# Half-width third norm behind key sums, 512-column row items, a rounded joint Hadamard, a halved last quad

**Profiler page.** The page is one execution under the profiler, slowest core; times in us unless marked ns, Lnnn a source line. Parts: engine busy times, 40 slices in busy tenths (PEclk is TensorE's granted clock), DMA queues, the critical chain, the costliest instruction groups (busy, mean ns, idle before and its releaser), DMA issues.

```text
span 195.1 us, 3884 instructions; the slowest of 8 cores (193.3 to 195.1 us)
## 1 busy us (share of the span) xinstructions
PE 186.0 (95%) x1566; PEld 155.1 (80%) x1566; DVE 138.0 (71%) x259; ACT 97.7 (50%) x212; POOL 24.0 (12%) x42
## 2 busy tenths in 40 slices
PE   7699999999998999999999899999999999999992
PEld 7599879977776766777776598999999999886771
DVE  0276459149479789789989895999697569979301
ACT  2352573656977946397569141285355025913000
POOL 2001600001650640082001100200000000000000
PEclk9998889999999999999999998999999999999999
DMA  5999966989980050230500292601565330000101
GB/s 88 304 296 254 320 145 174 190 166 330 205 312 24 0 193 25 66 152 13 205 3 3 82 234 118 215 2 41 177 215 194 93 146 0 0 3 0 47 0 47
DMA packets 9692, 24.81 MB, mean 127 GB/s; under 512 B 1839, under 2 KB 3119, under 8 KB 9676
## 3 DMA queue, kind: packets, MB, share of 16 engines
q1 hardware_dynamic: 9676, 24.58, 43.6%
HBM read 24.11 MB, written 0.46 MB: 126 GB/s over the span
## 4 chain that ended last, share of the span: by engine, by line
PE 73%; DVE 17%; DMA 4%; ACT 2%; issue 2%; POOL 1%
PE bank L91 19%; PE bank L93 19%; PE bank L92 18%; DVE slot_lo L907 5%; DMA raw<-in_xk 4%; PE bank L494 2%; DVE fly L1070 2%; PE bank L467 2%; DVE fly L1069 2%; DVE work L965 2%; PE bank L569 2%; PE bank L565 2%; PE bank L505 1%; PE bank L511 1%; PE bank L475 1%
## 5 line engine op out<-in xcount | busy, mean ns | idle before, releaser
L907 DVE TENSOR_TENSOR slot_lo<-raw,slot_hi 128x1024 fp32r<-128x1024 f32 (+3 forms) x48 | 51.4, 1107 | 16.3 <-ACT slot_hi L723 16.1
L723 ACT ACTIVATE slot_hi<-raw 128x1024 fp32r<-128x1024 f32 (+3 forms) x48 | 44.2, 972 | 12.2 <-DMA raw<-in_xk 7.6
L91 PE MATMUL bank<-slot_hi,xt_hi 128*112 128x256 f32 (+1 forms) x96 | 33.2, 346 | 0.7 <-DVE xt_lo L954 0.7
L93 PE MATMUL bank<-slot_hi,xt_lo 128*112 128x256 f32 (+1 forms) x96 | 30.8, 321 | 0.0
L92 PE MATMUL bank<-slot_lo,xt_hi 128*112 128x256 f32 (+1 forms) x96 | 30.8, 321 | 0.0
L91 PE MATMUL bank<-xt_hi,slot_hi 128*128 128x224 f32 x96 | 27.6, 287 | 0.1
L93 PE MATMUL bank<-xt_hi,slot_lo 128*128 128x224 f32 x96 | 26.4, 275 | 0.0
L92 PE MATMUL bank<-xt_lo,slot_hi 128*128 128x224 f32 x96 | 26.2, 273 | 0.0
L91 PE MATMUL bank<-slot_hi 128*128 128x376 f32 (+1 forms) x56 | 22.4, 401 | 2.1 <-DVE slot_lo L907 2.1
L92 PE MATMUL bank<-slot_lo,slot_hi 128*128 128x376 f32 (+1 forms) x56 | 20.8, 371 | 0.0
L93 PE MATMUL bank<-slot_hi,slot_lo 128*128 128x376 f32 (+1 forms) x56 | 20.7, 370 | 0.0
(11 more groups left out here) (117 smaller groups left out, 308.7 us busy)
## 6 DMA issues: line engine op xcount, KB each, us to landing
raw<-in_f SPq DMA_DIRECT2D x16, 512.0 KB, 5.1
raw<-in_g SPq DMA_DIRECT2D x8, 512.0 KB, 4.8
raw<-in_xk SPq DMA_DIRECT2D x4, 256.0 KB, 7.8
raw<-in_xv SPq DMA_DIRECT2D x2, 512.0 KB, 11.0
raw<-in_wq SPq DMA_DIRECT2D x2, 512.0 KB, 13.2
raw<-in_wk SPq DMA_DIRECT2D x2, 512.0 KB, 13.5
raw<-in_wv SPq DMA_DIRECT2D x2, 512.0 KB, 16.1
raw<-in_wo SPq DMA_DIRECT2D x8, 128.0 KB, 5.7
```

Of the source, the lines that this page charges most:

```text
L91: pe.matmul(out, w[0], m[0], start=start, stop=False, skip_group_check=skip)
L93: return pe.matmul(out, w[1], m[0], start=False, stop=stop, skip_group_check=skip)
L723: act.activation(hi, raw, ACT.Copy).then_inc(slot_hi[SLOT[name]], 1)
L907: dve.tensor_tensor(lo, raw, f32(hi), ALU.subtract).then_inc(slot_lo[SLOT[name]], 1)
```

**Old kernel.**

| what | before |
|---|---|
| time, median of 3 (range) | 197.33 us (196.99 to 197.72) |
| profiled execution, its own time | 197.21 us |
| span of the slowest core (of all) | 195.1 us (193.3 to 195.1) |
| TensorE matmul busy | 186.0 us (95%), 1566 instructions |
| VectorE busy | 138.0 us (71%) |
| ScalarE busy | 97.7 us (50%) |
| GpSimd busy | 24.0 us (12%) |
| granted TensorE clock, slowest core | 0.984 |
| chain that ended last | PE 73%, DVE 17%, DMA 4%, ACT 2%, issue 2%, POOL 1% |

**Computes.**

```python
x = x + self_attn(layernorm(x))                 # 16 heads of 32, q/k/v folded by Wdown, Wup, then Wo
h = layernorm(x)
p = softmax(clip(where(mask, q(h) @ k(ctx).T / sqrt(32), -10000), -50, 50))
d = clip(residual_scale, 0, 0.3) * ((p @ v(ctx)) @ Wo.T + bo)
x = x + layernorm(d) * gamma + beta
h = layernorm(x)                                # the "third norm"
hidden = fwht(silu(h @ W1.T) * (h @ W3.T))      # 2048 wide, scaled by 1/sqrt(2048)
x = x + hidden @ W2.T
```

**Modification.** Five things are edited. (1) The last key sums run before the transposes of row 0's third norm, and that norm, its transposes, its hi copy and its lo subtraction go in two halves of 256 channels, the second half in another bank. (2) A row item's gate and up, each 256 columns, become one matmul of 512 columns per pass, whose moving operand is two runs of 256. (3) The joint Hadamard takes float32r operands: ScalarE rounds the hidden values to a hi part, GpSimd subtracts the lo part, and TensorE makes two passes. (4) Row 1's last down quad goes in two halves of columns into two banks, with an add and a store for each. (5) At the self output weight VectorE forms the lo part of the attention outputs ahead of the second half's split.

```diff
+HALVES = slice(0, D // 2), slice(D // 2, D)
...
-        had = sb("had", [P, P])
+        had = sb("had", [P, P], F32R)
+        had_raw = over("had_raw", "had", [P, P])
...
+        def chunk_runs(c):
+            return [part[:].rearrange("p (w c d) -> p c w d", w=2, c=KC) for part in slots[SLOT[f"f{c}"]]]
...                                                            # sync engine
-            for j in range(NB):
-                sp.wait_ge(s["out_ready"], j + 1)
-                sp.dma_start(dram["out"][j], x[:, j]).then_inc(s["out_done"], 16)
+            sp.wait_ge(s["out_ready"], 1)
+            sp.dma_start(dram["out"][0], x[:, 0]).then_inc(s["out_done"], 16)
+            for n, r in enumerate(HALVES):
+                sp.wait_ge(s["out_ready"], n + 2)
+                sp.dma_start(dram["out"][1][:, r], x[:, 1, r]).then_inc(s["out_done"], 16)
...                                                            # GpSimd, at its end for p = 4 to 7
+            def joint_lo(p):
+                pool.wait_ge(s["hj_hi"], p - 3)
+                if p >= 6:
+                    pool.wait_ge(s["hd_ready"], p - 1)
+                pool.tensor_tensor(hj_lo[p % 2], hj[p % 2], f32(hj_hi[p % 2]), ALU.subtract).then_inc(s["hj_lo"], 1)
...                                                            # TensorE
+            def transpose_third(half, out):
+                if half:
+                    pe.wait_ge(s["xn_done"], 2 * NB + 1)
+                else:
+                    pe.wait_ge(s["xn_half"], 1)
+                for c in (2 * half, 2 * half + 1):
+                    last = pe.transpose(out[:, c * T:(c + 1) * T], xn[:, 0, c * P:(c + 1) * P], ident[0:T, 0:T])
+                last.then_inc(s["xt_ready" if half else "xt_half"], 1)
...
+            def up_row(p, parts=range(KC)):
+                (j,), c = ITEMS[p]
...
+                out = bank[p % 4][0:T, :].rearrange("t (w d) -> t w d", w=2)
+                for kc in parts:
+                    if p == 0 and kc == 2:
+                        pe.wait_ge(s["xt_lo_done"], 5)
+                    last = three_pass(pe, out, both(xt, slice(None), kc, slice(j * T, (j + 1) * T)), both(chunk_runs(c), slice(None), kc),
+                                      kc == 0, kc == KC - 1)
-                        for kc in range(KC):
-                            last = three_pass(pe, bank[p % 4][0:T, part * HC:(part + 1) * HC], both(xt, slice(None), kc, slice(j * T, (j + 1) * T)),
-                                              both(w, slice(None), kc), kc == 0, kc == KC - 1)
...                                                            # hadamard(p) of a joint item
-                    pe.wait_ge(s["rhf_done"], p + 1)
+                    pe.wait_ge(s["hj_hi"], p - 3)
                     pe.wait_ge(s["near_step"], 2 * (p - 1))
-                    pe.matmul(bank[4 + p % 2][:, 0:2 * PT], had[:], hj[p % 2], start=True, stop=True).then_inc(s["hd_ready"], 1)
+                    pe.matmul(bank[4 + p % 2][:, 0:2 * PT], had[:], hj_hi[p % 2], start=True, stop=False)
+                    pe.wait_ge(s["hj_lo"], p - 3)
+                    pe.matmul(bank[4 + p % 2][:, 0:2 * PT], had[:], hj_lo[p % 2], start=False, stop=True).then_inc(s["hd_ready"], 1)
...                                                            # down(j, quad)
+                ending = quad == QUADS[-1]
+                for r, out in ((HALVES[0], bank[7]), (HALVES[1], bank[0])) if j and ending else ((slice(0, D), bank[6 + j]),):
...
-            transpose_x(2, 0, out_bank(0, 1))
-            cross_attend(NB * KT - 1)
-            pe.wait_ge(s["had_in"], 16)
+            key_sums(NB * KT - 1)
+            transpose_third(0, out_bank(0, 1))
             pe.wait_ge(s["cexp_done"], HQ * NB * KT)
-            pe.wait_ge(s["xt_lo_done"], 5)
+            transpose_third(1, bank[3])
+            weighted(NB * KT - 1)
+            pe.wait_ge(s["had_done"], 1)
+            pe.wait_ge(s["xt_lo_half"], 1)
...                                                            # ScalarE, and VectorE's apply_third, x_lo_third alike
+            def x_hi_third(half, src):
...
+                c = slice(2 * half, 2 * half + 2)
+                act.activation(xt[0][:, c, 0:T], src[:, 2 * half * T:2 * (half + 1) * T].rearrange("p (c t) -> p c t", c=2),
+                               ACT.Copy).then_inc(s["xt_hi_done" if half else "xt_hi_half"], 1)
...
+            def joint_hi(p):
+                act.wait_ge(s["rhf_done"], p + 1)
+                if p >= 6:
+                    act.wait_ge(s["hd_ready"], p - 1)
+                act.activation(hj_hi[p % 2], hj[p % 2], ACT.Copy).then_inc(s["hj_hi"], 1)
...
+            split_hi("xo", 1)
+            act.wait_ge(s["had_in"], 16)
+            act.activation(had[:], had_raw[:], ACT.Copy).then_inc(s["had_done"], 1)
...                                                            # ScalarE's loop over items
                     turned(p - 1)
+                if p not in TURNED:
+                    joint_hi(p)
                 if p >= 2 and p - 2 in TURNED:
...                                                            # VectorE
+            outputs_lo(0)
             split_lo("wo", 1)
-            outputs_lo(0)
...
-            apply(2, 0)
+            apply_third(0)
+            apply_third(1)
             context_values(1, 2, out_bank(0, 0))
-            x_lo(2, 0, out_bank(0, 1))
+            x_lo_third(0, out_bank(0, 1))
+            x_lo_third(1, bank[3])
...
             for j in range(NB):
                 add_ffn(j)
+            add_ending()
```

More of the change, by code:

```diff
@@ L97, in both @@
     return [part[index] for part in pair]
-SEMS = ("padded consts_done ident_in fold_in fold_placed had_in bk_in small_in bo_hi bo_done share_done gamma_done yvar_done bv_in norm_in bo_in "
-        "stats_done aggr_done veps_done rstd_done xn_done xt_ready xt_hi_done xt_lo_done "
+SEMS = ("padded consts_done ident_in fold_in fold_placed had_in had_done hj_hi hj_lo bk_in small_in bo_hi bo_done share_done gamma_done yvar_done bv_in norm_in bo_in "
+        "stats_done aggr_done veps_done rstd_done xn_done xt_ready xt_hi_done xt_lo_done xn_half xt_half xt_hi_half xt_lo_half "
         "folds_ready folds_done q_ready qraw_done qf_ready q_done k_ready k_done v_ready v_done "
@@ L197, in build @@
         hj = [work[:, 896 + n * 448:896 + (n + 1) * 448] for n in range(2)]
+        hj_parts = over("hj_parts", "work", [P, 2, 2, 2 * PT], F32R, skip=3264)
+        hj_hi, hj_lo = ([hj_parts[:, part, n] for n in range(2)] for part in range(2))
         rows_h = [work[0:T, 1792 + n * HC:1792 + (n + 1) * HC] for n in range(4)]
@@ L272, in _ @@
             sp.dma_start(bo_raw[:], dram["bo"].to_broadcast([P, D])).then_inc(s["bo_in"], 16)
-            sp.dma_start(had[:], dram["had"]).then_inc(s["had_in"], 16)
+            sp.dma_start(had_raw[:], dram["had"]).then_inc(s["had_in"], 16)
             sp.wait_ge(s["k_ready"], 2)
@@ L296, in _ @@
                 load(f"g{n}")
-            for j in range(NB):
-                sp.wait_ge(s["out_ready"], j + 1)
-                sp.dma_start(dram["out"][j], x[:, j]).then_inc(s["out_done"], 16)
-            sp.wait_ge(s["out_done"], 16 * NB)
+            sp.wait_ge(s["out_ready"], 1)
[3 more added lines that the diff above has]
+                sp.dma_start(dram["out"][1][:, r], x[:, 1, r]).then_inc(s["out_done"], 16)
+            sp.wait_ge(s["out_done"], 48)
         @block.gpsimd
@@ L362, in _ @@
                 inverse_deviation(2, j)
+            for p in range(len(ITEMS)):
+                if p not in TURNED:
+                    joint_lo(p)
         @block.tensor
@@ L497, in cross_scores, with key_sums @@
                             last.then_inc(s["cs_ready"], 1)
-            def cross_attend(s_):
+            def key_sums(s_):
                 j, kt = s_ // KT, s_ % KT
-                pe.wait_ge(s["cv_done"], s_ + 1)
                 for h in range(HQ):
@@ L507, in cross_attend, with weighted @@
                 last.then_inc(s["cz_ready"], 1)
+            def weighted(s_):
+                j, kt = s_ // KT, s_ % KT
+                pe.wait_ge(s["cv_done"], s_ + 1)
                 for mt in range(KC):
@@ L514, in cross_attend @@
                 last.then_inc(s["cav_ready"], 1)
+            def cross_attend(s_):
+                key_sums(s_)
+                weighted(s_)
             def cross_output(j):
@@ L525, in cross_output @@
                 pe.matmul(out, share[:], bo[:], start=False, stop=True).then_inc(s["y2_ready"], 1)
-            def up(p, which=(0, 1)):
-                rows_, c = ITEMS[p]
-                for part in which:
-                    split_ready(f"f{c}", part)
[L532 to L537, removed]
-                            for kc in range(KC):
[L539 to L546, removed]
-                        for kc in range(KC):
-                            last = three_pass(pe, bank[p % 4][0:T, part * HC:(part + 1) * HC], both(xt, slice(None), kc, slice(j * T, (j + 1) * T)),
```

(91 more changed lines are left out.)

**Estimate beforehand.** TensorE, busy 95% of the span, was taken to bound the kernel where the change acts. Gains of 0.3 + 1.4 + 0.6 + 0.5 + 0.3 = 3.1 us off 197.33 gave 194.2 us, range 193.2 to 195.9.

**Effect.** The kernel now needs 1.1% less time.

The changed kernel takes 195.0 us, the median of its runs, against 197.22 us for the kernel before in the same comparison. The ratio is 0.9887 with a 95% interval of 0.9849 to 0.9925: 1.1% faster, 2.2 us. One of its six executions took 204.78 us, with the cores of one die at a lower clock, and the ratio leaves it out. The forecast was 194.2 us, with a range of 193.2 to 195.9.

A forecast was written before the change was run, and what follows sets the result against it.

The forecast's parts named there:

- The joint Hadamard: Joint items on TensorE: two rounded passes (0.41 us) replace each 0.76 us fp32 product, subtraction hidden on GpSimd; 1.4 us gained.
- The end: Last add (0.69 us) half as wide, last store half as large, smaller matmuls give back 0.05; 0.3 us gained.
- The self output's weight: Self output: the 0.7 us wait for xt_lo goes, but transposes need GpSimd's scores at 63.94 us; 0.5 us gained.
- Row items in 512 columns: Gate and up: 96 matmul pairs become single ones, about 0.005 us a pair; 0.4 us, 0.1 lost to VectorE's levels.
- The third norm: Third norm's transposes: key sums (0.95 us) fill TensorE's 0.6 us wait for VectorE; 0.6 us gained.
- The way to the other side: Row items' two-run operand steps 0.26 us, costing 2.9 us, and GpSimd's joint subtraction is late: near 198.4 us; slower 0.04.
- The opening: Whole change: TensorE is busy 95% of the span, so work or waits removed there come off the end nearly whole.

**Why the prediction was right, and where its terms missed.**

The main cause of the 2.2 us is work and waiting taken off TensorE's queue, and nearly half of it is the joint Hadamard. In an execution of the same kernel with that product put back to fp32, the time from the first folding product (the first matmul on the attention outputs of row 0, near 57 us) to the end of the span rose by 1.10 us (133.81 to 134.91, median core); put alone into the kernel before, the rounded product took 1.2 us off the stretch that holds it (23.39 to 22.21). The next part is the halved end, 0.8 us, and then the third norm behind the key sums, 0.56 us, which is read from the two traces and was not undone by itself. The sum of 3.1 us was 0.5 too high against the 2.6 us that the stretches between the same events on TensorE give (median of the eight cores, all stretches behind the first folding product), and three of its five terms were far from their measures. That the time still fell into the range is in part luck: the row items (0.4 us), the self output (0.4) and the Hadamard (0.2) brought less than forecast, and the end brought 0.5 us more.

**The joint Hadamard (forecast 1.4 us): right in mechanism, measured 1.2.** Four fp32 products of 0.76 us became two rounded passes each. The distance from a product's start to the next matmul's start, taken alone, hides this. The timeline of TensorE in the kernel before, core 5, and then the same place in the changed kernel:

```profile
145.26 0.92 PE L565 MATMUL bank<-work,had 128*128 128x448 f32 x2
145.67 0.61 PE L91 MATMUL bank<-xt_hi,slot_hi 128*128 128x224 f32 x1
146.12 0.27 PE L92 MATMUL bank<-xt_lo,slot_hi 128*128 128x224 f32 x1
```

```profile
143.29 0.37 PE L612 MATMUL bank<-hj_parts,had 128*128 128x448 f32 x1
143.50 0.36 PE L614 MATMUL bank<-hj_parts,had 128*128 128x448 f32 x1
143.70 0.27 PE L93 MATMUL bank<-xt_hi,slot_hi 128*128 128x224 f32 x1
143.80 0.28 PE L94 MATMUL bank<-xt_lo,slot_hi 128*128 128x224 f32 x1
```

In both the next item starts after 0.41 us, but behind the fp32 product its first step takes 0.45 us, behind the rounded passes 0.10. That is 0.35 us a product, as forecast. The Trainium skill, "FP8 and Floating Point Precision", section "TensorE Precision Notes", has true fp32 go through the array in four passes; the trace agrees, since 0.41 and 0.35 are 0.76 us, 3.8 times the 0.20 us of one pass.

The forecast said that GpSimd's subtraction takes about 0.93 us and hides behind the next item. It took 1.15 to 1.17 us, and behind the last joint item, where only one row item comes between, it came late. The timeline of the changed kernel there, core 0:

```profile
153.68 0.58 ACT L859 ACTIVATE hj_parts<-work 128x448 fp32r<-128x448 f32 x1 [2.52 <-DVE work L1132]
154.33 1.16 POOL L339 TENSOR_TENSOR hj_parts<-work,hj_parts 128x448 fp32r<-128x448 f32 x1 [4.51 <-ACT hj_parts L859]
...
155.19 0.37 PE L612 MATMUL bank<-hj_parts,had 128*128 128x448 f32 x1
...
155.54 0.19 PEld L614 LDWEIGHTS bank<-hj_parts,had 128*128 128x128 f32 x1 [0.39 <-POOL hj_parts L339]
155.54 0.47 PE L614 MATMUL bank<-hj_parts,had 128*128 128x448 f32 x1
155.85 0.39 PE L93 MATMUL bank<-slot_hi,xt_hi 128*112 128x512 f32 x1
```

The first pass starts at 155.19, the subtraction ends at 155.49, and the second pass starts at 155.54, 0.35 us after the first instead of 0.21. It also holds the next item back longer, 0.31 us instead of 0.20. So this product takes 0.66 us (0.64 to 0.67 on the eight cores) where the two before it take 0.41 and 0.42. That is 0.25 us, the missing 0.2 and a little more. By these rows a subtraction of 0.93 us would have ended at 155.26, before the second pass was due at 155.40 (an estimate). The forecast had taken that price from a product of GpSimd with a broadcast operand, and it had no term for ScalarE's rounding, 0.58 us, which comes first.

**The end (forecast 0.3 us): measured 0.8, the step that was mis-sized most.** It counted the narrower add (0.26 us, as measured by storing row 1 in one piece behind the two adds) and gave the store almost nothing. Halving the last store was worth 0.42 us on even cores and 0.62 on odd ones: its landing fell from 2.3 to 1.9 and from 2.4 to 1.8 us, with 112 KB where 224 KB stood. The two smaller matmul groups cost nothing that shows (17.63 and 17.65 us). The Trainium skill, "DMA: Bandwidth & Descriptors", section "Anatomy of one DMA — SWDGE (gpsimd) path", gives for that path a fixed part of about 2.0 us and bytes over 436 GB/s: an estimate by it is 0.26 us for 112 KB. These stores are issued by the sync engine, and here the runs show more, 0.4 to 0.6 us.

**The self output's weight (forecast 0.5 us): measured 0.1.** That step said that the wait for xt_lo (the lo part of the attention outputs) goes, and that only part comes back because GpSimd's normalised scores are ready at 63.94 us. The 0.5 us does not follow from that time. On the core that it was read on, the transposes that need the scores had begun at 64.30 us in the kernel before:

```profile
64.30 0.55 PE L467 MATMUL bank<-ident,work 112*112 112x112 f32 x4
```

So with the scores at 63.94 no more than 0.36 us could be won, and about 0.2 if the transposes start 0.15 us after GpSimd's end, as they do in the changed kernel. There the scores also come 0.13 us later, counted from the first folding product. The lines of VectorE, then GpSimd, then TensorE, core 0 of the changed kernel:

```profile
59.82 0.62 DVE L1044 TENSOR_TENSOR xt_lo<-bank,xt_hi 128x448 fp32r<-128x448 f32 x1
60.36 1.22 DVE L981 TENSOR_TENSOR slot_lo<-raw,slot_hi 128x1024 fp32r<-128x1024 f32 x1
...
62.96 0.18 DVE L1034 RECIPROCAL rtotal<-total 112x4 f32<-112x4 f32 x1
...
63.22 0.93 POOL L320 TENSOR_TENSOR work<-work,rtotal 112x448 f32<-112x448 f32 x1 [4.87 <-DVE rtotal L1034]
...
64.30 0.57 PE L496 MATMUL bank<-ident,work 112*112 112x112 f32 x4 [0.76 <-POOL work L320]
```

Counted from the first folding product, TensorE comes to the end of the self output 1.0 us sooner than before and then waits 0.76 us at the next transposes, which start less than 0.1 us sooner. Nor was the time a limit of GpSimd, as the forecast took it. GpSimd waits for a reciprocal that VectorE's queue reaches at 62.96, behind two maxima. With the reciprocal moved ahead of them and nothing else changed, that wait vanished and the stretch fell by another 0.45 us, from 15.31 to 14.86. What the reorder had won was there; one line of queue order withheld it.

**Row items in 512 columns (forecast 0.4 us, less 0.1): measured a loss of 0.1.** The forecast took one step of 0.118 us for 256 columns, read in items 0 and 1 on one core, for all 96 pairs. That core was an exception there (granted clock 1.00 as on the others, cause open): on the seven others the step in items 0 and 1 is 0.114 us, so a pair takes 0.227, less than one wide matmul's 0.232. Item 2 with 256 columns put back has 0.113. But in items 8 to 11 the step is 0.118 to 0.119 on every core, before and with 256 columns put back, and so it is in item 3 with them put back. There a pair takes 0.237 against 0.230. So 36 pairs lose 0.005 us each, and 60 have the gain that was forecast, but waits take most of that back. With 512 columns item 9 is 0.08 us shorter (2.76 against 2.84 us), and in item 10 TensorE waits 0.28 us for VectorE's levels instead of 0.16; the forecast had this wait, at 0.1 us. The stretch from the fourth to the eighth row Hadamard came out the same either way (32.30 and 32.31 us). With 256 columns put back in all row items, the kernel took 0.13 us less (133.81 to 133.68). Why the same instruction steps by 0.114 us in one place and by 0.118 in another, at the same granted clock, stays open.

**The third norm (forecast 0.6 us): right in size, measured 0.56.** The key sums fill the wait for the normalised rows, and the halves come in time. Which of the two, the order or the halves, does how much of it is not shown. The timeline of TensorE, core 6, has no idle time in front of the transposes:

```profile
106.64 1.12 PE L532 MATMUL bank<-work,ones 125*32 125x448 f32 x8
107.70 0.60 PE L405 MATMUL bank<-ident,xn 112*128 112x112 f32 x4
108.24 0.97 PE L542 MATMUL bank<-work,v 125*32 125x112 f32 x32
109.15 0.49 PE L93 MATMUL bank<-slot_hi,xt_hi 128*112 128x512 f32 x1
```

**The way to the other side**, a moving operand in two runs that steps by 0.26 us instead of 0.23, did not come about: the step is 0.232 us. GpSimd's lateness did, but for one item and 0.25 us. The step put the time near 198.4 us; the forecast's 194.2 and its 2.9 us for the slower steps make 197.1, and no row was given for the other 1.3.

The opening, that time taken off TensorE's queue comes off the end nearly whole, held for the Hadamard and the third norm, and failed for the self output and the later row items, where the next wait took it back. (At the end TensorE no longer bounds: there the last add and the last store do.) The timed gain of 2.2 us is 0.4 short of the 2.6 of the stretches; the part ahead of them begins with weight loads, differs by up to 2.8 us between cores of one run (55.78 to 58.57), and sets which core is slowest. In the changed kernel's profiled execution the slowest core also stood still for 0.93 us before a group of key sums, with no releaser to be seen; its fellows didn't. That stall is not explained.

**What to carry to other kernels.**

A wait removed from the bounding engine is worth what the next wait on that engine leaves of it, and the next wait's time must be followed back: if it ends in a queue that does something else first, moving one instruction there may be the other half of the gain. A difference of 2% between two steps is to be read on several cores, and in several places of the kernel, before it is multiplied by a hundred. The cost of an instruction can lie behind the start of the next one, so two variants are compared over a stretch that reaches past both. At the end of a kernel the last store's size counts beside its fixed part, so splitting it so that only a small piece follows the last sum can be worth more than hiding the arithmetic.

**What the runs showed of the hardware.**

- On TensorE, with float32r and 112 stationary columns, a matmul of 512 columns stepped by about 0.232 us in all row items (medians 0.229 to 0.235). Two of 256 took 0.227 us in items 0 to 2 on most cores and 0.237 in items 3 and 8 to 11 on all, at the same granted clock of 1.00. Halving the number of instructions saved nothing in all.
- An fp32 product of 448 columns let the next matmul start after 0.41 us, as two float32r passes do, but the step behind that was 0.45 us instead of 0.10.
- When the second of two float32r passes was held up by 0.14 us, the matmul behind it was held up by 0.1 us more.
- A store of 112 rows of 1 KB landed 1.8 to 1.9 us after its issue, one of 112 rows of 2 KB after 2.3 us on even cores and 2.4 on odd ones; at the end of the program that was worth 0.42 and 0.62 us.
- GpSimd's float32r subtraction of 128 x 448 took 1.15 to 1.17 us, against 0.93 us for its float32 product of 112 x 448 with a broadcast operand.
- The stretch that holds the joint products took 22.18 to 22.23 us on every core of the six profiled kernels that round them, while the times of whole runs scattered by 1 us and more, mostly in the first 57 us.
